# A graph-attention kernel: order of the first stage, of head 0's words and of the last moments

### What does this kernel compute?

```python
# x (6144, 512), adj (6144, 6144) int32, W (512, 512), b (512), aw (8, 64, 2)
h = (x @ W.T + b).reshape(N, 8, 64).transpose(1, 0, 2)
a = jnp.einsum('hnd,hdk->hnk', h, aw)
scores = leaky_relu(a[:, :, 0][:, :, None] + a[:, :, 1][:, None, :], 0.2)
scores = jnp.where(adj > 0, scores, -1e9)
p = jnp.where(adj > 0, softmax(scores, axis=2), 0.0)
out = jnp.einsum('hij,hjd->hid', p, h).transpose(1, 0, 2).reshape(N, 512)
result = layernorm(x + out)          # over the 512 features, eps 1e-5
```

### What does the change do?

TensorE makes the score weights first, from W loaded in four blocks, and the 16 early projections all stand between the scores. The words of head 0 start at step 6, and the early tiles' values come in steps 4 to 19. Raw adjacency has 7 slots in place of 4, which leaves head 0's words 8 ring slots in place of 11. VectorE compares 14 further masks. The row words are stored and head 1's are loaded amid the raw loads. Both packings stand ahead of the first scaled values. The last head has 17 GpSimd words in place of 18; its early moments follow VectorE's last word, and VectorE takes the last sums straight from the accumulators. A table of groups takes the place of the function that made it (not shown).

```diff
--- before.py
+++ after.py
 XS = 8
-RAW = 4
+RAW = 7
...
 SEVENTEEN = (2, 4, 7, 10, 13, 16, 18, 21, 24, 27, 30, 32, 35, 38, 41, 44, 46)
-EIGHTEEN = (2, 4, 7, 9, 12, 14, 17, 19, 22, 24, 27, 29, 32, 34, 37, 39, 41, 43)
...
-POOL_TILES = (FOURTEEN, SIXTEEN, SEVENTEEN, SIXTEEN, SEVENTEEN, SIXTEEN, SEVENTEEN, EIGHTEEN)
+POOL_TILES = (FOURTEEN, SIXTEEN, SEVENTEEN, SIXTEEN, SEVENTEEN, SIXTEEN, SEVENTEEN, SEVENTEEN)
 DVE_TILES = tuple(tuple(k for k in range(TILES) if k not in tiles) for tiles in POOL_TILES)
-FIRST = 3
-PROJECTS_AT = tuple(k for k in range(FIRST, 46) if k % 7 in (3, 6))
-EARLY = FIRST + len(PROJECTS_AT)
+PROJECTS_AT = (2,) + tuple(range(2, 46, 3))
+EARLY = len(PROJECTS_AT)
...
-EARLY_STEPS = tuple(LEADING + 27 * i // EARLY for i in range(EARLY))
+EARLY_STEPS = tuple(LEADING + i for i in range(EARLY))
...
 DVE_REST_EVERY = 4
-TAKES_FIRST, TAKES_AFTER = 11, 5
+TAKES_AFTER = 4
 YS = 4
-DVE_MASKS = 6
-ATTENDS_FROM, ATTENDS_UNTIL = 4, 45
-WORDS_AHEAD = 6
+MASKS_FIRST = 6
+MASKS_OF_DVE = tuple(range(MASKS_FIRST)) + tuple(range(8, TILES, 3))
+ATTENDS_FROM, ATTENDS_UNTIL = 6, 43
+WORDS_AHEAD = 5
...
 PLACE_FIRST_AT = 30
-S_WORDS_AT = 3
+S_WORDS_AT = 0
+ROWS_STORED_AT, WORDS_LOADED_AT = 20, 24
 SPREAD_AT = 2
-RAW_FREE_AT = 44
+RAW_FREE_AT = 41
 FEW = RING - RAW
...
+DEN_GROUPS = ((3, 16, 20), (11, 0, 4), (11, 20, 24), (19, 4, 8), (19, 24, 28), (27, 8, 12), (27, 28, 32), (35, 12, 16), (35, 32, 36),
+              (38, 36, 39), (41, 39, 42), (44, 42, 45), (46, 45, 47), (47, 47, 48))
...
 PLACE_AT = 34
-WARMING = 16
+WARMING = 10
+X_FIRST = 3
...
 OUT_AT = 29
-EARLY_MOMENTS_AT = 41
...
+def masks_before(of_dve, i):
+
+    return sum((k in MASKS_OF_DVE) == of_dve for k in range(i))
...
-    return min(TILES, DVE_MASKS + 7 * j // 4)
+    return min(TILES, MASKS_FIRST + 7 * j // 4)
...
-    small_loaded, wn_loaded, bias_loaded = sem("small_loaded"), sem("wn_loaded"), sem("bias_loaded")
+    small_loaded, bias_loaded = sem("small_loaded"), sem("bias_loaded")
+    wn_loaded = [sem(f"wn_loaded{b}") for b in range(FB)]
...
-        if i < DVE_MASKS:
-            engine.wait_ge(masks_compared, i + 1)
+        if i in MASKS_OF_DVE:
+            engine.wait_ge(masks_compared, masks_before(True, i + 1))
         else:
-            engine.wait_ge(masks_made, i - DVE_MASKS + 1)
+            engine.wait_ge(masks_made, masks_before(False, i + 1))
...
+
+            def load_words(h):
+
+                if h >= 2:
+                    sp.wait_ge(s_placed, h)
+                    sp.wait_ge(excess_set, words_before(POOL_TILES, h - 1))
+                sp.dma_start(s_sb[:, h % 2, :], t["s_rows"][h * RT:(h + 1) * RT, :].rearrange("t i -> (t i)").unsqueeze(0)
+                             .broadcast_to([P, ROWS])).then_inc(s_loaded, 16)
...
-            load_x(0)
+            sp.dma_start(small[:, :], t["small"]).then_inc(small_loaded, 16)
+            for b in range(FB):
+                sp.dma_start(w_n[:, b, :], t["w_n"][b * P:(b + 1) * P, :]).then_inc(wn_loaded[b], 16)
+            for i in range(X_FIRST):
+                load_x(i)
...
                 sp.dma_start(w_t[:, kb, :], t["w_t"][kb * P:(kb + 1) * P, :]).then_inc(wt_loaded[kb], 16)
-            sp.dma_start(small[:, :], t["small"]).then_inc(small_loaded, 16)
-            for i in range(1, FIRST):
-                load_x(i)
-            sp.dma_start(w_n, t["w_n"].rearrange("(b f) k -> f b k", f=P)).then_inc(wn_loaded, 16)
-            for i in range(FIRST, XS):
+            for i in range(X_FIRST, XS):
...
                 load_raw(i)
+                if i == ROWS_STORED_AT:
+                    sp.wait_ge(rows_out, 1)
+                    sp.dma_start(t["s_rows"], s_rows[:, :]).then_inc(rows_stored, 16)
+                if i == WORDS_LOADED_AT:
+                    sp.wait_ge(rows_stored, 16)
+                    load_words(1)
...
-
-            sp.wait_ge(rows_out, 1)
-            sp.dma_start(t["s_rows"], s_rows[:, :]).then_inc(rows_stored, 16)
-            sp.wait_ge(rows_stored, 16)
-
-            def load_words(h):
-
-                if h >= 2:
-                    sp.wait_ge(s_placed, h)
-                    sp.wait_ge(excess_set, words_before(POOL_TILES, h - 1))
-                sp.dma_start(s_sb[:, h % 2, :], t["s_rows"][h * RT:(h + 1) * RT, :].rearrange("t i -> (t i)").unsqueeze(0)
-                             .broadcast_to([P, ROWS])).then_inc(s_loaded, 16)
-
-            load_words(1)
...
                 pe.wait_ge(small_loaded, 16)
-                pe.wait_ge(wn_loaded, 16)
-                for kb in range(KB):
-                    for b in range(FB):
-                        nc.tensor.matmul(ps_wa[:, kb, :], w_n[:, b, kb * P:(kb + 1) * P], aw_sb[:, b, :],
-                                         start=b == 0, stop=b == FB - 1)
                 for b in range(FB):
-                    last = nc.tensor.matmul(ps_wa[:, KB, :], b_col[:, b:b + 1].broadcast_to([P, P]), aw_sb[:, b, :],
-                                            start=b == 0, stop=b == FB - 1)
+                    nc.tensor.matmul(ps_wa[:, KB, :], b_col[:, b:b + 1].broadcast_to([P, P]), aw_sb[:, b, :],
+                                     start=b == 0, stop=False, skip_group_check=True)
+                for b in range(FB):
+                    pe.wait_ge(wn_loaded[b], 16)
+                    for kb in range(KB):
+                        last = nc.tensor.matmul(ps_wa[:, kb, :], w_n[:, b, kb * P:(kb + 1) * P], aw_sb[:, b, :],
+                                                start=False, stop=b == FB - 1, skip_group_check=True)
...
                 nc.tensor.matmul(s_ps[0][:, 0:4 * P], warm[:, 0:P], warm[:, :], start=True, stop=True)
-            for i in range(FIRST):
-                project_tile(i)
...
             pe.wait_ge(wa_split, 2)
-            i = FIRST
+            i = 0
...
                 score_tile(k)
-                if k in PROJECTS_AT:
+                for _ in range(PROJECTS_AT.count(k)):
...
                 if h == 0 and slot_of(n) >= FEW:
-                    act.wait_ge(masks_made, TILES - DVE_MASKS)
+                    act.wait_ge(masks_made, masks_before(False, TILES))
+                    act.wait_ge(masks_compared, masks_before(True, TILES))
...
                 act.wait_ge(projected, i + 1)
-                if i < FIRST:
-                    act.wait_ge(scored, i + 1)
...
-            def take_sums(h, b=slice(0, BANKS)):
-                nc.scalar.activation(sums[:, :, :].rearrange("p (b t) c -> p b (t c)", b=BANKS)[:, b, :],
-                                     acc[h % 2][:, b, 0:PER_BANK * PAIR], ACT.Copy).then_inc(sums_out, 1)
-
-            lead_x(0)
+            def take_sums(h):
+                nc.scalar.activation(sums[:, :, :].rearrange("p (b t) c -> p b (t c)", b=BANKS),
+                                     acc[h % 2][:, :, 0:PER_BANK * PAIR], ACT.Copy).then_inc(sums_out, 1)
+
+            for i in range(X_FIRST):
+                lead_x(i)
...
             taken = 0
-            for i in range(1, TILES):
+            for i in range(X_FIRST, TILES):
                 lead_x(i)
-                if taken < EARLY and i >= (TAKES_FIRST + taken if taken < FIRST else min(PROJECTS_AT[taken - FIRST] + TAKES_AFTER, TILES - 1)):
+                if taken < EARLY and i >= min(PROJECTS_AT[taken] + TAKES_AFTER, TILES - 1):
...
                     taken += 1
+            for i in range(taken, EARLY):
+                take_h(i)
...
             nc.scalar.activation(r_expo[:, :], r_arg[:, :], ACT.Exp, scale=1.0 - ALPHA).then_inc(exps_set, 1)
-            masks, seen = DVE_MASKS, 0
+            masks, seen = MASKS_FIRST, 0
             for j in range(LATE):
+                if j == S_WORDS_AT:
+                    take_words()
...
                     lead_values(m)
-                if j == S_WORDS_AT:
-                    take_words()
                 for i in range(masks, masks_by(j)):
-                    make_mask(i)
+                    if i not in MASKS_OF_DVE:
+                        make_mask(i)
...
             nc.scalar.activation(spare_act[:, :], eps[:, :], ACT.Sqrt, bias=eps[:, 0:1])
-            act.wait_ge(heads_added, HEADS - 1)
-            for b in range(BANKS):
-                act.wait_ge(banks_done, b + 1)
-                take_sums(HEADS - 1, slice(b, b + 1))
...
                 if h == 0:
-                    wait_mask(dve, m if slot_of(n) < FEW else TILES - 1)
+                    wait_mask(dve, m)
+                    if slot_of(n) >= FEW:
+                        dve.wait_ge(masks_made, masks_before(False, TILES))
+                        dve.wait_ge(masks_compared, masks_before(True, TILES))
...
-            for kb in range(KB):
-                dve.wait_ge(w_led, kb + 1)
-                nc.vector.scalar_tensor_tensor(out=w_parts[:, 1, kb, :], in0=w_t[:, kb, :], scalar=W_SCALE, in1=w_parts[:, 0, kb, :],
-                                               op0=ALU.mult, op1=ALU.subtract).then_inc(w_split, 1)
-            top_x(0)
-            rest_x(3)
```

(50 more changed lines are left out.)

### Where does the old version spend its time?

The page is one execution under the profiler, slowest core; times in us unless marked ns, Lnnn a source line. Parts: engine busy times, 40 slices in busy tenths (PEclk is TensorE's granted clock), DMA queues, the critical chain, the costliest instruction groups (busy, mean ns, idle before and its releaser), DMA issues.

```text
span 439.7 us, 12967 instructions; the slowest of 8 cores (430.4 to 439.7 us)
## 1 busy us (share of the span) xinstructions
PE 369.5 (84%) x5633; PEld 282.4 (64%) x5633; DVE 343.1 (78%) x473; ACT 342.5 (78%) x473; POOL 327.1 (74%) x276
## 2 busy tenths in 40 slices
PE   6899989887777877979878998988989889798781
PEld 2555554344444444545668988988889889797771
DVE  2478988885546157327699999999999999999864
ACT  3545673578596478744799999999999999999943
POOL 2555983346475367466789999999999998999961
PEclk9969999989999799869999999999999989999988
DMA  7958987566566255601510101001001000000003
GB/s 187 307 154 202 244 226 233 146 212 187 173 169 203 78 176 158 190 0 51 156 63 3 39 3 28 14 3 37 3 3 40 1 39 4 1 3 3 1 1 144
DMA packets 19176, 42.70 MB, mean 97 GB/s; under 512 B 2176, under 2 KB 2224, under 8 KB 19120
## 3 DMA queue, kind: packets, MB, share of 16 engines
q1 hardware_dynamic: 19120, 41.88, 32.8%
HBM read 39.23 MB, written 2.65 MB: 95 GB/s over the span
## 4 chain that ended last, share of the span: by engine, by line
PE 30%; POOL 30%; ACT 20%; DVE 8%; DMA 5%; issue 5%; SPq 1%; POOLq 0%; DVEq 0%
POOL word L888 20%; PE acc L425 10%; PE acc L475 9%; ACT word L531 7%; ACT word L537 6%; PE s_ps L425 5%; PE acc L477 5%; DVE word L711 3%; DMA x_in<-x_t_dram 3%; POOL place L898 3%; POOL place L893 3%; ACT mask L521 3%; ACT place L571 2%; DVE y L692 2%; POOL res L923 1%
## 5 line engine op out<-in xcount | busy, mean ns | idle before, releaser
L475 PE MATMUL acc<-place,word 128*128 128x130 f16 x2304 | 215.6, 223 | 51.8 <-POOL word L888 26.3
L475 PEld LDWEIGHTS acc<-place,word 128*128 128x128 bf16 x2304 | 205.0, 99 | 63.3 <-POOL word L888 31.9
L711 DVE SCALAR_TENSOR_TENSOR word<-s_ps,r_word,mask 128x768 f32<-128x768 f32 x253 | 236.9, 1002 | 3.1 <-ACT s_sb L542 2.8
L888 POOL TENSOR_TENSOR word<-word,mask 128x768 f32<-128x768 f32 x131 | 202.3, 1573 | 28.5 <-ACT word L537 26.6
L477 PE MATMUL acc<-place,word 128*128 128x65 f16 x2304 | 213.4, 194 | 0.0
L477 PEld LDWEIGHTS acc<-place,word 128*128 128x128 f16 x2304 | 204.3, 99 | 2.6
L531 ACT ACTIVATE word<-s_sb,neg_r_word 128x768 f32<-128x768 f32 x131 | 121.9, 936 | 0.9 <-PE acc L477 0.9
L537 ACT ACTIVATE word<-word,r_word 128x768 f32<-128x768 f32 x131 | 121.9, 937 | 0.5
L425 PE MATMUL acc<-w_parts,place 128*128 128x512 f16 x432 | 104.1, 393 | 5.0 <-DVE w_parts L717 2.2
L898 POOL TENSOR_TENSOR place<-y,place 128x512 f16<-128x512 f32 x48 | 55.3, 1163 | 44.4 <-ACT place L571 44.3
L425 PEld LDWEIGHTS acc<-w_parts,place 128*128 128x128 f16 x432 | 41.0, 101 | 53.5 <-issue 8.4
(11 more groups left out here) (95 smaller groups left out, 180.6 us busy)
## 6 DMA issues: line engine op xcount, KB each, us to landing
raw<-adj_t_dram SPq DMA_DIRECT2D x48, 384.0 KB, 3.9
x_in<-x_t_dram SPq DMA_DIRECT2D x48, 256.0 KB, 5.3
s_sb<-s_rows_dram SPq DMA_DIRECT2D x7, 384.0 KB, 3.8
res<-x_dram SPq DMA_DIRECT2D x6, 256.0 KB, 4.2
out_dram<-res SPq DMA_DIRECT2D x6, 256.0 KB, 2.2
place<-w_t_dram SPq DMA_DIRECT2D x4, 256.0 KB, 6.9
place<-w_n_dram SPq DMA_DIRECT2D x1, 1024.0 KB, 11.4
x_biased_dram<-res SPq DMA_DIRECT2D x4, 256.0 KB, 2.6
```

The costliest lines, as they stand in the source:

```text
L475: nc.tensor.matmul(out, hi[:, i * P:(i + 1) * P], v, start=m == 0 and place == 0, stop=False, skip_group_check=True)
L711: nc.vector.scalar_tensor_tensor(out=word[:, slot_of(n), :], in0=s_ps[h % 2][:, 0:ROWS], scalar=r_word[:, k, h:h + 1], in1=mask[:, k, :], ...
L888: nc.gpsimd.tensor_tensor(tile, tile, mask[:, tile_at(h, m), :], ALU.mult).then_inc(pool_words, 1)
```

### How fast was the old version?

| | us |
|---|---|
| median of 3 runs | 442.07 (438.0 to 442.83) |
| profiled execution | 441.71 |
| its span, slowest core | 439.7 (cores 430.4 to 439.7) |
| TensorE matmul busy | 369.5 |
| VectorE busy | 343.1 |
| ScalarE busy | 342.5 |
| GpSimd busy | 327.1 |
| HBM read, written | 39.23 MB, 2.65 MB |

### Faster or slower?

The kernel now needs 7.5% less time.

The changed kernel takes 407.89 us (median of 4 runs, 407.01 to 408.43) against 441.63 us; the ratio is 0.9247, 95% interval 0.919 to 0.9304, so it is 33.7 us faster. The forecast was 424 us and a range down to 412 us; the gain is nearly twice the 18 us forecast. Executions in which pairs of cores were granted less clock ran some per cent longer; ratios and times leave them out, but for the one experiment in which every execution had such pairs. The profiled execution took 408.0 us, its span on the slowest core is 406.2 us (401.2 to 406.2), and TensorE is busy for 360.0 us in place of 369.5.

The account below looks back on a forecast made before the run. TensorE, starved, paces the middle stage; x transfers hold the front; ScalarE and VectorE fill the seven heads. Savings of 10 (middle) + 3 (row words) + 3 (front) + 2 (end) = 18 us give 424 us; 8 in 10 for 412 to 436.

Parts of the forecast that it names:

- Direction and place: Middle stage, about 73 to 215 us: TensorE paces it but is starved, busy 15.3 of 20 us from 80.
- a value's own chain of scaling, leading part and rest: Middle stage: TensorE waits 21.8 us for y, lead, rest on VectorE, ScalarE and GpSimd, as words follow their values at once.
- I count 10 us of the 21.8: Middle stage: trailing words, later starts and moved masks save 10 us of TensorE's 21.8 us wait; some returns.
- ScalarE's load: Middle stage: falls by about 13 us with the new word order and 14 of 42 masks on VectorE, 0.5 us each.
- Row words, 3 us: End of the middle stage: storing row words amid raw loads removes 3 us; ScalarE waits 2.8 us for the reload.
- First stage, 3 us: Front: score weights made first hide behind transfers; of 8 us, 3 are kept because x transfers already hold the stage.
- a wait of some 3 us behind the score weights: Front: TensorE does 3.5 us of small multiplies, then waits some 3 us; 8 us with the bias part.
- the DMA share of 91%: Front: DMA engines 91% busy around a 6.8 us wait at 50.3, taken as x transfers holding the stage.
- Packing first: Start of the middle stage: packing delays the first scaled values; in the slow case it starves TensorE by 5 us.
- The 2 us forecast at the end: Last head: one GpSimd word fewer saves 1.6 us, two bank sums without ScalarE's copy about 0.5; 2 counted.

Follow-up runs that it names:

- the one experiment in which every execution had such pairs: The kernel before with only the order of head 0 made new (early values, words, denominator groups): 427.03 us, ratio 0.9686 (0.9596 to 0.9776).

### Why was the prediction wrong?

**The main cause.** TensorE had to wait for the last of five values before it could use the first, because the denominators were split in groups of five and a word was attended only 4 or 5 values behind. This stopped TensorE seven times, 20.5 to 23.0 us in all on each core. The change attends words 5 to 13 values behind and so passes over the groups. Splitting the denominators by two values in the kernel before, and nothing else, took it from 440.18 to 411.77 us (ratio 0.9355, 0.9296 to 0.9415): 28.4 us, where the whole change gave 33.7. The changed kernel with the old order of head 0 (early values spread over 27 steps, words from step 4 and six ahead, the old groups) took about 436 us, 28 us more, with the seven waits again, 22.8 us. The other edits together were worth about 5 us (ratio 0.9894, 0.9845 to 0.9943, of that kernel to the kernel before).

**Direction and place: right.** The prediction said that TensorE paces the middle stage and is starved there, and that a larger distance between values and words would free it. What it named as awaited, a value's own chain of scaling, leading part and rest, was not it: TensorE waited for the denominators of the whole group.

**The step that failed: "I count 10 us of the 21.8".** The prediction took half of the wait as lasting, for masks and words in ScalarE's queue. It took the wait for a queue's delay, which comes back in part, and not for a dependence on a later value, which goes nearly as a whole. The wait fell from 21.8 to 1.8 us. The evidence stood in the trace before: the waits were seven, at even distances of 13 to 15.5 us, each released as the denominators' operation on GpSimd ended. The Trainium skill, "Perfetto Trace Analysis", section Optimization Strategy, says that the same gap repeating on an engine that should be saturated can mean too few buffers. Here the gaps repeated, but it was the group's size, since the fine groups removed them with the same buffers, and the change did with three ring slots fewer for head 0.

**The term that was missing: the clock.** The sum had waits alone. On the slowest core of the kernel before, the granted clock from 84 to 215 us was 0.92, and it was 1.00 in the changed kernel's middle stage (82 to 182 us). A projection took 2.6 us at the full 2.4 GHz, and 4.3 us behind the wait of 4.8 us, part of it at 1.2 GHz. An estimate from these rows: 8% of 131 us is 10.5 us, at most, since part of the low clock fell into idle time. The measured split fits it. Regrouping alone, with TensorE's list of instructions as it was, took 28.1 us out of the middle stage: 21.1 us of TensorE's idle time and 6.8 us of its busy time, with a mean clock of 0.98 there in place of 0.94. In the change, with the row words stored last as before so that the stage ends at the same place, the parts were 20.9 us idle and 9.2 us busy.

Not every wait cost clock. On core 5 of the kernel before, the granted clock was 1.00 from 100 to 142 us, across three waits of 2.7 to 3.2 us, and 0.58 from 143 to 150 us, around the one of 4.8 us; it was low again behind the last two of the seven, of 2.4 and 2.9 us (0.67 from 177 to 181 us, 0.59 from 191 to 198). What separates them no run here shows. The Trainium skill, "TensorE: Matmul & The Clock Gate", section HAM oscillation, describes a kernel whose TensorE falls back to the low clock at each repeated wait; the trace agrees for three of these seven waits and not for the other four.

**ScalarE's load: a side cause at most.** The prediction gave the 14 masks moved to VectorE (0.5 us each) a share in freeing TensorE. In the changed kernel the twenty masks of VectorE took 18.2 us, 0.92 us each on the mean. With masks and raw slots put back the changed kernel took about 411 us (ratio 0.9329, 0.929 to 0.9369), some 3 us more, but this overlaps the change's own interval (0.919 to 0.9304).

**Row words, 3 us: seen, but not in the time.** With store and reload of the row words last again, head 1's row words were copied 3.1 us later, and the rest of the kernel was 2.8 us shorter; the time was about 410 us (0.9294, 0.9247 to 0.9341), not apart from the change's.

**First stage, 3 us: missed.** It ended at 71.1 us against 71.9 (medians of the cores, which spread over 4 us). The prediction counted a wait of some 3 us behind the score weights and held the rest of the stage to be paced by x transfers. In the trace before, the wait behind the weights was 0.6 us, and TensorE was busy for 40.5 to 41.8 of the 42 us from 27 to 69 us: it paced the stage itself, and the 19.05 of 20 us beside the DMA share of 91% said so. There was little wait to take out. The chain of the kernel after on core 4, the last to end its first stage, start and length:

```profile
7.28 6.84 PE s_ps L380 x32
...
14.60 2.29 DVE w_sum L715
16.88 4.63 DVE w_parts L718 x3
21.56 5.24 PE acc L417 x18
...
66.09 2.62 PE acc L417 x12
```

On this core the weights took 6.84 us (3.48 before), since each of their 32 multiplications took 0.37 us in place of 0.26; on four other cores the median stayed at 0.26. The first projection then stood for 3.0 us until W's rest was there, which comes behind the sum of W on VectorE, and went on at 21.56 us. From 27 to 69 us TensorE was busy for 42.00 of 42 us on seven of the eight cores.

**Packing first, and the end.** The first scaled values came 7.6 us behind the first stage in place of 4.4; the middle stage was shorter in spite of it. The 2 us forecast at the end were not seen: from the copy of head 1's row words to the last GpSimd record it is 219.3 us against 217.2, and 216.5 against 217.2 where the row words are last in both, so 0.7 us less at most. That mixes the heads with the end, and neither the last head's share of words nor its moments was changed alone; this stays open. It is also open why early values in steps 4 to 19 gain nothing: with them spread over 27 steps and the old groups back, but the words late as in the change, the kernel took about 405 us, ratio 0.9199 (0.9138 to 0.9259) against 0.9247 (0.919 to 0.9304).

### What carries over to other kernels?

When an engine waits several times at even distances, count what the program batches at that distance before sizing the gain: a consumer that needs an item of a batch waits for the batch's last item, so either the batch must be small or the consumer must trail by more than its size. Such a wait goes nearly as a whole once the distance is large enough (21.8 us became 1.8), and clock that TensorE lost behind pauses can come back on top (6.8 us of busy time with the groups alone). Try the smallest edit that breaks the suspected dependence: one list changed gave 28.4 us here, and the whole change 33.7. And before pricing a transfer that stands in the chain, look whether the engine that does the work was idle beside it: here it was busy for 19.05 of 20 us.

### What did the runs show of the hardware?

Pairs of cores can be granted less clock in windows in which TensorE never pauses, while the others keep it. In the kernel before with the new order alone, core 0 had 0.81 and core 2 had 1.00 in the same windows; both TensorEs were busy for 20.00 of 20 us in each, and the middle stage ended at 195.9 us on core 0 and at 180.8 on core 2. Windows from 120 to 160 us, first of core 0, then of core 2:

```profile
120.00:140.00 20.00, 20.00 (x153) 11.01 (x152) 11.33 (x16) 17.05 (x25) 14.65 (x16) 0.81 0.70 199
140.00:160.00 20.00, 20.00 (x150) 10.87 (x148) 12.90 (x16) 15.98 (x24) 15.14 (x14) 0.81 0.61 180
```

```profile
120.00:140.00 20.00, 20.00 (x190) 11.94 (x189) 16.50 (x18) 19.17 (x29) 19.25 (x17) 1.00 0.71 216
140.00:160.00 20.00, 20.00 (x181) 11.62 (x180) 13.24 (x16) 17.20 (x26) 15.98 (x15) 1.00 0.73 226
```

It needs no kernel without waits: in the profile of the changed kernel with the old order of head 0, cores 6 and 7 had a mean of 0.78 over the middle stage, and the other six 0.93 or 0.94. What decides which pair it is, no run here shows.

A mask compared on VectorE took 0.55 us in each of the six of the kernel before, but between 0.55 and 1.48 us (median 0.69, mean 0.92) in the twenty of the changed one, where GpSimd is busy up to 20.00 of 20 us. No run here separates the cause.
